# The order of indirect gathers and scatters on GpSimd in the message stretch of a graph network kernel

## The diff under test

GpSimd's program of the message stretch is reordered: group h's gathers are interleaved with the scatters of group h-1 rather than those of group h-2. The instructions, their number, buffers and waits are the same, and the other engines' programs are untouched.

```diff
@@ -773,22 +773,16 @@
                     gather(0, 0, k, False)
                 for k in range(4):
                     gather(0, 1, k, False)
-                for k in range(4):
-                    gather(1, 0, k, True)
                     scatter(0, 0, k, first=k == 0)
-                with pool.Fori(1, ITERS - 1) as i:
+                with pool.Fori(1, ITERS) as i:
+                    for k in range(4):
+                        gather(i, 0, k, True)
+                        scatter(i - 1, 1, k)
                     for k in range(4):
                         gather(i, 1, k, True)
-                        scatter(i - 1, 1, k)
-                    for k in range(4):
-                        gather(i + 1, 0, k, True)
                         scatter(i, 0, k)
                 for k in range(4):
-                    gather(ITERS - 1, 1, k, True)
-                    scatter(ITERS - 2, 1, k)
-                for half in range(2):
-                    for k in range(4):
-                        scatter(ITERS - 1, half, k)
+                    scatter(ITERS - 1, 1, k)
                 pool.wait_ge(q.rev_stored, 16 * T)
```

## The computation

```python
def _propagate(node_states, fi, ti, W1, b1, W2, b2):
    edge_inputs = jnp.concatenate([node_states[fi], node_states[ti]], axis=-1)
    h = jax.nn.relu(edge_inputs @ W1 + b1)
    messages = h @ W2 + b2
    return jax.ops.segment_sum(messages, ti, num_segments=node_states.shape[0])
agg = _propagate(node_states, from_idx, to_idx, msg_W1, msg_b1, msg_W2, msg_b2)
agg = agg + _propagate(node_states, to_idx, from_idx, rev_W1, rev_b1, rev_W2, rev_b2)
...
return node_states + mlp_out
```

## Where the time went without the edit

| quantity | value |
|---|---|
| time before, median of 3 runs | 7010.24 us (6999.69 to 7024.61) |
| profiled execution: own time | 6996.98 us |
| profiled execution: span | 6995.3 us |
| PE busy | 5115.0 us (73%) |
| DVE busy | 4204.5 us (60%) |
| ACT busy | 2409.5 us (34%) |
| POOL busy | 4690.9 us (67%) |
| L757 gathers of x_src and x_dst, 392 each | 390.5 us and 376.0 us busy |
| L768 scatters, 392 | 641.0 us busy |
| window 800 to 1200 us, inside the stretch | PE 238.66, DVE 171.92, ACT 110.77, POOL 303.10 us busy of 400; DMA share 0.43 |

### Profiler output for the unedited kernel

One profiled execution on the slowest core, in us unless ns is written; L12 is line 12 of the kernel. 1 busy time (PEld: TensorE's weight loads), 2 busy tenths in 40 slices (PEclk: granted clock), 3 DMA queues, 4 the chain that ended last, 5 costly groups with the idle time before them and its releaser, 6 DMA issues. The chain is left out here.

```text
span 6995.3 us, 108993 instructions
## 1 busy us (share of the span) xinstructions
PE 5115.0 (73%) x20523; PEld 2933.0 (42%) x20523; DVE 4204.5 (60%) x11543; ACT 2409.5 (34%) x5720; POOL 4690.9 (67%) x4342
## 2 busy tenths in 40 slices
PE   1655565565549888977773999788299977756998
PEld 1443444444425555544441444444144433322443
DVE  2444444444436656555558887333688867778998
ACT  0222222222223333334441222455222247742443
POOL 1777777777757777767761777777177777732666
PEclk8888888878879999989996999999699989977999
DMA  7444444444436667759982665888256669944665
GB/s 203 97 98 103 97 97 97 96 97 104 97 102 206 199 194 194 192 153 291 299 273 70 178 191 176 263 279 287 84 172 187 195 203 294 292 162 114 175 182 149
DMA packets 841567, 1214.26 MB, mean 174 GB/s; under 512 B 180826, under 2 KB 382528, under 8 KB 840153
## 3 DMA queue, kind: packets, MB, share of 16 engines
q1 hardware_dynamic: 516927, 677.56, 32.1%
q0 software_dynamic: 181984, 248.06, 17.1%
q10 hardware_dynamic: 142560, 287.61, 10.9%
HBM read 702.24 MB, written 558.34 MB: 180 GB/s over the span
## 5 line engine op out<-in xcount | busy, mean ns | idle before, releaser
L1759 POOL DMA_INDIRECT src_rows_g<-x_rows,gidx_g x1176 | 1216.2, 1034 | 414.8 <-issue 351.3
L2263 POOL DMA_INDIRECT x_rows<-rows_n,sidx_n x784 | 897.7, 1145 | 574.0 <-ACT node_scores L2345 331.6
L2296 PE MATMUL p_sum_n<-scaled_n,gat_f 128*128 128x512 f32 x2352 | 1082.3, 603 | 0.0
L768 POOL DMA_INDIRECT sums_out<-rev_rows,ridx x392 | 641.0, 1635 | 233.6 <-issue 142.4
L2384 DVE TENSOR_TENSOR scaled_n<-difference_n,p_wide_n 128x512 f32<-128x512 f32 x1176 | 727.6, 680 | 42.5 <-DMA difference_n<-differences 36.8
L2263 POOL DMA_INDIRECT out<-normal_n,sidx_n x392 | 385.3, 983 | 399.8 <-ACT normal_n L1642 302.1
L2296 PEld LDWEIGHTS p_sum_n<-scaled_n,gat_f 128*128 128x128 f32 x2352 | 433.0, 191 | 517.9 <-issue 511.0
L1954 DVE TENSOR_TENSOR difference_g<-dst_t_g,p_src_g 128x512 f32<-128x512 f32 x294 | 202.1, 687 | 630.9 <-DMA differences<-difference_g 595.4
L969 DVE TENSOR_TENSOR hidden<-hid,b_edge 128x256 f32<-128x256 f32 x392 | 166.4, 425 | 674.8 <-PE hid L861 674.8
L2335 ACT ACTIVATE new_t_n<-sums_t_n,bias_cols 128x512 f32<-128x512 f32 x294 | 212.1, 721 | 999.8 <-DVE sums_t_n L2412 998.9
L757 POOL DMA_INDIRECT x_src<-in_x,gidx x392 | 390.5, 996 | 192.8 <-issue 122.0
(11 more groups left out here) (345 smaller groups left out, 10805.7 us busy)
## 6 DMA issues: line engine op xcount, KB each, us to landing
alone_in_g<-x_first_t SPq DMA_DIRECT2D x294, 256.0 KB
differences<-difference_g ACTq DMA_DIRECT2D x294, 256.0 KB
difference_n<-differences SPq DMA_DIRECT2D x294, 256.0 KB
x_rows<-alone_rows_g ACTq DMA_DIRECT2D x196, 272.0 KB
hidden_before_t<-hid_cols SPq DMA_DIRECT2D x98, 512.0 KB
hidden_before<-hidden_before_t SPq DMA_DIRECT2D x98, 512.0 KB
own_parts<-own_part_g ACTq DMA_DIRECT2D x196, 256.0 KB
ends_t_n<-own_parts SPq DMA_DIRECT2D x196, 256.0 KB
```

Of the source, the lines that this page charges most:

```text
L768: pool.indirect_dma_start(sums_out[:, :], bass.IndirectOffsetOnAxis(ap=ridx[:, half, k:k + 1], axis=0), rev_rows[:, half, k, :], None, com ...
L1759: pool.indirect_dma_start(rows[:, slot, c, :], None, x_rows[:, :], bass.IndirectOffsetOnAxis(ap=gidx[:, slot, c:c + 1], axis=0)).then_inc( ...
L2263: pool.indirect_dma_start(table[:, :], bass.IndirectOffsetOnAxis(ap=sidx[:, slot, c:c + 1], axis=0), normal[:, slot, c, :] if last else ro ...
L2296: mm = nc.tensor.matmul(p_sum[place][:, :], s.gat_f[:, layer, h * D:(h + 1) * D], scaled[:, place, h, :], start=h == 0 and not last, stop= ...
```

## On the chip

The edit cost 20.4% of the run time.

| | kernel before | changed kernel |
|---|---|---|
| median time | 7004.97 us (6996.24 to 7024.61) | 8434.91 us (8431.05 to 8455.09) |
| ratio to before, 95% interval | | 1.2039 [1.2017, 1.206] |
| profiled execution: own time, span | 6996.98 us, 6995.3 us | 8455.09 us, 8453.2 us |
| POOL busy in the whole run | 4690.9 us | 4668.7 us |
| first to last start of VectorE's "src" copy, one per group | 144.4 to 1982.6 us | 143.9 to 3432.9 us |

The changed kernel is 1430 us slower. The rows on VectorE's "src" copy, with which it starts each group, place the loss in the message stretch: 97 x (33.91 - 18.95) = 1451 us, against 1458 us between the two profiled spans. GpSimd's busy time did not grow.

The account below looks back on a forecast made before the run. GpSimd was taken to set the message stretch's pace; losing overlap, a group takes 2.5 + 17.15 + 13.4 = 33.0 us, plus 0.8, against 18.9, about 14.4 x 97 = 1400 us more: 8410 us, range 8210 to 8580.

Parts of the forecast that it names:

- What bounds the stretch before: Message stretch: GpSimd sets the pace with two gathers and one scatter, about 4.47 us a tile, 17.9 us a group.
- The period of the new order: Message stretch: 33.0 us a group plus 0.8 us allowance, 33.8 us against 18.9 us before.
- end of last gather to VectorE's start: Start of the new period: 2.5 us from a group's last gather until VectorE starts the group.
- compute up to the written indices: VectorE's part of the period: 17.15 us of compute until the group's scatter indices are written.
- three times scatter and gather pair: GpSimd, after the indices: three scatters with the other three gather pairs, 3 x 4.47 = 13.4 us.
- stores meeting the first scatters, lower PE clock: Allowance of 0.8 us a group: stores that meet the first scatters, and a lower PE clock after longer idling.
- cut from 14.9 to 14.4 us a group: Message stretch: loss a group lowered for waits of the first groups and a similar tail; times 97, about 1400 us.
- the indices and sums would always be ready: Rival: GpSimd keeps 4.47 us a tile and sheds at most 97 us, about 6950 us; chance of faster 0.02.
- only the fourth scatter's wait for its sums would show: Milder miss: only the fourth scatter's 4.9 us shows, 98 x 4 = 390 us, giving 7400 us; no chance of its own.
- it hides behind the wait for the indices: Fourth scatter's wait for sums from the next group's first tile, about 4.9 us after the last gather, hides inside the compute.

## Afterwards

### Why the prediction was right, with one term named wrongly

**The main cause.** The reordering made the message stretch 1451 us longer, 33.91 us instead of 18.95 us for each group of four tiles, because a group's first scatter must wait for scatter indices that VectorE writes in one copy at the end of the group's compute, and GpSimd, working in program order, keeps the next group's other three gather pairs behind that scatter. VectorE cannot start the next group until those gathers have landed, so about 20.5 us of landing, compute and hand-over and 13.3 us of issue follow one another instead of overlapping. It was shown by taking the one dependency away: with the new order kept and the indices made tile by tile, the time fell from 8434.91 to 7442.57 us (the same edit on the old order left the time at 0.9985 [0.997, 0.9999] of before). What is left over the kernel before, 458 us, goes with a second wait, that of each group's fourth scatter for its sums (574.5 us in the whole run), which in the changed kernel is over long before the one for the indices. In the changed kernel a scatter follows the gathers of its own tile by four tiles, before by eight. A lag of six tiles, which leaves one gather pair behind the waiting scatter instead of three, took 7452.18 us; a lag of seven, which leaves none of that group, 7073.69 us.

**What bounds the stretch before: right.** The prediction said that GpSimd sets the pace with 4.47 us a tile, 17.9 us a group, of 18.9 us measured. So whatever stops it for longer lengthens the stretch: the 1458 us between the profiled spans appear as its idle time in front of the scatters and gathers of the stretch (up 1475 us before the scatters, down 17 us before the x_src gathers).

**The period of the new order: right in structure and sum.** It forecast 33.8 us a group; 33.91 us was measured. Its terms against one period of the trace:

| term | forecast | trace of the changed kernel |
|---|---|---|
| end of last gather to VectorE's start | 2.5 us | 2.10 us (1205.23 to 1207.33) |
| compute up to the written indices | 17.15 us | 17.43 us (to 1224.76) |
| indices written to scatter started | not in the sum | 1.02 us (to 1225.78) |
| three times scatter and gather pair | 13.4 us | 13.33 us (to 1239.11) |
| stores meeting the first scatters, lower PE clock | 0.8 us | stores: 0.23 us, inside the row above, if it is they (see below); clock: inside the compute |

**The step that was wrong: what the added 0.8 us stood for.** It was put down to stores that would hold up the first scatters and to a lower PE clock. The profile puts only 5.9 us of the whole run down to scatters that waited for one another's data. Of the kernel before, the view of what ended the idle time in front of the scatters has (us, times):

```profile
  DMA sums_out<-rev_rows,ridx: 84.1, 55
```

Most of these 84.1 us stood in front of a group's first scatter (72.6 us), and in the changed kernel that one starts 13.55 us after the scatter before it has ended (1212.23 to 1225.78). A little may hide under "issue": in front of the second and third scatters of a group the idle time is above the usual 0.30 us (0.53 us at 1230.48), 29 us in all, 0.3 us a group, and no releaser is named for it. The right-hand column of the table has instead a hand-over that the sum left out: 1.02 us from the end of the index copy to the start of the scatter that it releases. The PE clock did fall, but it is a small term. Windows of the changed kernel (start:end, length, busy us and count of PE, PEld, DVE, ACT and POOL, then granted clock, DMA share and GB/s):

```profile
1207.00:1214.00 7.00, 4.99 (x17) 3.84 (x18) 3.02 (x12) 1.32 (x4) 2.78 (x3) 0.50 0.11 10
1218.00:1224.00 6.00, 3.89 (x19) 2.56 (x18) 2.60 (x11) 1.99 (x6) 0.00 (x0) 1.00 0.00 0
```

After 18.49 us without work TensorE runs the first tiles of a group at a granted 0.50 (1.2 GHz) and the last at 1.00 (2.4 GHz). From VectorE's start to the written indices it is 17.55 us on average, against 16.89 us in the kernel before (four groups at the start and two at the end left out of both). If all of that is the clock's, it is 0.66 x 97 = 64 us of 1430.

That 33.8 us came so near to 33.91 us is in part luck: the landing was put 0.40 us too long and the compute 0.28 us too short, 1.02 us of hand-over were left out, and an allowance made for other reasons filled the gap.

**The total: right.** 8410 us was forecast and 8434.91 us measured. The sum was cut from 14.9 to 14.4 us a group for first groups and tail. Little of that saving is there: the profiled executions are 14.96 us a group apart, the medians 1430 / 97 = 14.74 us. Without the cut the forecast would have been 7010 + 14.9 x 97 = 8455 us.

**The rivals named.** That the indices and sums would always be ready fell at once; its 6950 us are also not what its sum gives, as 7010 - 97 = 6913 us. That only the fourth scatter's wait for its sums would show (7400 us) did not happen either, but close to that price appears once the index wait is gone: with indices for each tile GpSimd waited 574.5 us for those sums, and the kernel took 7442.57 us. In the changed kernel this wait is in the trace too, 5.38 us in each period, and the 11.00 us stop for the indices comes behind it. The prediction's claim that it hides behind the wait for the indices is borne out by the timeline; a kernel with that wait alone removed was not tried. The two are not independent costs to add: the one that ends later sets the period.

**How the profile showed it.** The waits view had put 1136.7 us in front of the scatters down to "issue", which would read as the engine's own time. The timeline shows that most of it is one stop of about 11 us in each period, which ends 1.02 us after the index copy. With a lag of six tiles the same stop carries the name of the copy (510.6 us in 82 times). A large "issue" entry in front of an instruction with several waits is a question, and the time lag to what other engines finished answers it.

The end of a gather in these rows is not its landing: the index copy that waits for the last gather's data starts 1.80 us after that gather's end (1205.23 to 1207.03). The Trainium skill, Perfetto Trace Analysis, section "DMA Instruction — SWDGE (GPSIMD)", says that the profiler ends such an instruction when the last descriptor has been generated and not when the data has moved; the trace agrees with it by this 1.80 us. Whoever reads the gather's 0.95 us as its latency would make the period 1.8 us too short.

### What to carry to other kernels

Where one engine issues both the loads of the next work and the stores of the last in program order, a store moved forward holds back every load behind it: look for the latest signal that the store waits for, and count from there. A signal given once for a batch sets the least lag. Here a group's first scatter has to leave room for the three tiles gathered after its own and for 20.5 us of landing, compute and hand-over, which at 4.47 us a tile are 4.6 tiles: 7.6 by this estimate, and the measured price begins between eight and seven. A finer signal makes a shorter lag cheaper, not free: at four tiles the kernel still took 6.6% longer, for the fourth scatter's sums. At the old lag the finer signal gained next to nothing (ratio 0.9985). The price has a kink and no even slope: seven tiles cost 1.2%, six about 6.7%, four 20%.

### What the runs showed of the hardware that I had not expected

- A scatter that another engine releases starts about a microsecond later: 1.02 us after the index copy (1224.76 to 1225.78), 0.92 us after ScalarE's copy of the sums (1209.69 to 1210.61), and 1.00 us in the kernel with indices for each tile (1228.00 to 1229.00). Between GpSimd's own instructions, with nothing to wait for, the gap is 0.30 us.
- From the end of a group's last gather to VectorE's start it took 2.10 us in the changed kernel and 3.89 us with a lag of seven tiles, where SyncE had begun to issue 1,040 KB of transfers about a microsecond before that gather. That the transfers were the cause was not tried.
